# A gated layer with cross-attention: a new program with flat weights, raw int16 transposes, two PSUM regions and the up and down weights rounded on GpSimd

## The chip, the cores and the metric

The kernel runs on one core of one Trainium2 chip. The metric is the device time of one execution in microseconds (us); the median of three executions is 74.64 us. The core has a matrix engine (TensorE, PE in the rows; PEld is its weight load), a vector engine (VectorE, DVE), a scalar engine (ScalarE, ACT), a general engine (GpSimd, POOL) and a queue engine (SyncE, SP) that issues the DMAs. Each engine works through its own instructions in the order in which they are written, and stops at a semaphore wait until the count is there.

## The reference

Two sub-layers, both with fake quantisation. The scalars and zero points are inputs.

```
x = x + tanh(g_xattn) * matmul(fake_quant(layernorm(x)), fake_quant(ctx))   # x 2x256x512, ctx 2x512x512
y = layernorm(x)
yq = round(y * 127 / max|y| of its row) / (127 / max|y|)                     # bitlinear's input
wq = clip(round(w / mean|w|), -1, 1) * mean|w|                               # for w_gate, w_up, w_down
g = relu(yq @ wq_gate.T)**2 * (yq @ wq_up.T)                                 # 512 x 1376
out = x + tanh(g_ffn) * (quantised(g) @ wq_down.T)
```

The layer norm has no weights and uses eps 1e-5. mean|w| is over the whole weight matrix, so no column of a weight can be rounded before all of that matrix has been read and summed.

## The kernel before

The 512 rows of x are four tiles of 128 rows (t = 0 to 3; tiles 0 and 1 belong to batch 0, tiles 2 and 3 to batch 1). The hidden size 512 is four chunks of 128, the inner size 1376 eleven blocks of 128 (the last has 96). There is no scheduler: the order on each engine is the order of the code, and semaphores tie the engines together.

Front. The row statistics of x (L474), rounding of x to int16 (L531, L401) and clipping to bf16 (L540), transposes on PE (L796), copies to `p1t` (L552); ctx is rounded on ACT (L341) and POOL (L301) and clipped on DVE (L546). PE sums the columns of ctx (`sum_columns`, L814) and the rows of `p1t` (L823) for the zero points, and multiplies (`attend`, L832). ACT turns the column sums into a rest (L348), DVE and POOL add it to x (L565, L306), DVE adds the attention (L574).

Second norm. Statistics (L474), an inverse root refined by four small steps (`newton`, L509 to L512), centring on ACT (L357), the row maximum on DVE (L592), the scale, the rounding (L608, on DVE, f32 to f32 by adding a large constant), the transpose of the low f16 half (L806) and the copy to `x2t` (L614).

Weights. ACT sums the magnitudes of each piece (`sum_weights`, L335, three matrices, n = 0 gate, 1 up, 2 down), PE adds over partitions (`weight_total`, L839), DVE makes `wmean` and its inverse `winv` (L625, L629, L634). A third of each gate and up piece is rounded by POOL (L316), the rest by DVE (L641), the down weight wholly by POOL; DVE clips all (L648).

Products. `project(n, t)` (L856) writes three groups of 459 columns (the last 458) into a ring of five banks, in the order TURNS = gate 0, 1, 2, up 0, 1, gate 3, up 2, 3. ACT takes relu (L364) and square (L369, L374); DVE multiplies gate and up (`gated_product`, L716), takes the row maximum (L721) and makes a scale in three more small steps (L730, L734, L737). ACT rounds (L380; tile 3 on DVE, L771), PE transposes in two lots of 4 and 7 blocks (`turn_product`, L871), ACT copies to `prod_t` (L389), PE multiplies with the down weight (`down`, L886), DVE adds to x (L749), SP stores. PE's tail order is T0, up 3, D0 first lot, T1, D0 rest, D1, T2, D2 first lot, T3, D2 rest, D3 (T is a transpose, D a down product). Matmuls on a tile of zeros (L895) fill PE's pauses.

Of the kernel before, what the change touches and what calls it, by code (L numbers as in the profile page):

```python
# [22 lines left out]


def gated_layer(nc, x, ctx, w_gate_t, w_up_t, w_down_t, params, out):
    B, S, H = x.shape
    K = ctx.shape[1]
    I = w_gate_t.shape[1]
    T = B * S // P  # L40
    TB = S // P
    C = H // P
    KC = K // P
# [15 lines left out]
    WARM = [31, 12, 4, 4]


    out_part = [(t, 0, H) for t in range(T - 1)] + [(T - 1, 0, H // 2), (T - 1, H // 2, H)]


    down_part = [(0, 4), (4, 8), (8, NB)]

    with ExitStack() as stack:
# [26 lines left out]

        wg32 = sb("wg32", [P, C, I], F32)
        wu32 = sb("wu32", [P, C, I], F32)
        wd32 = sb("wd32", [P, NB, H], F32)
        wgq = sb("wgq", [P, C, I], BF16)
        wuq = sb("wuq", [P, C, I], BF16)
        wdq = sb("wdq", [P, NB, H], BF16)  # L100
        gated = sb("gated", [P, T, IP], F32)
# [11 lines left out]

        ln = sb("ln", [P, 2, 6, T], F32)
        amax = sb("amax", [P, T], F32)
        isx = sb("isx", [P, T], F32)
        gated_f = sb("gated_f", [P, T], F32)

        gq = sb("gq", [P, 3, T], F32)
        c_out = sb("c_out", [P, T], F32)  # L120
        part = sb("part", [P, 3, C], F32)
# [4 lines left out]

        VAR, ROOT, NEG_2_RSTD, SCALE, BIAS, STEP = range(6)  # L130

        P_MAX, P_INV, P_SCALE = range(3)

        ring = [psum(f"ring{i}", [P, 512], F32) for i in range(R)]
        bank_t = [psum(f"bank_t{i}", [P, 1024], F16) for i in range(2)]
        bank_o = psum("bank_o", [P, 512], F32)
        col_bank = [bank_o, ring[T]]
        row_bank = ring[T - 1]  # L140

        def turned(t, dt):

            return bank_t[t % 2][:].bitcast(dt)[:, 0:C * P]


        prm_in = sem("prm_in")
        x_in = [sem(f"x_in{t}") for t in range(T)]
        ctx_in = [sem(f"ctx_in{i}") for i in range(2 * B)]
        w_in = [[sem(f"w{n}_in{i}") for i in range(C if n < 2 else len(down_part))] for n in range(3)]  # L150
        out_done = sem("out_done")
        consts_ready = sem("consts_ready")
        zeros_ready = sem("zeros_ready")
        pool_step = sem("pool_step")
        tanh_ready = sem("tanh_ready")
        prm_ready = sem("prm_ready")
        dve_step = sem("dve_step")
# [8 lines left out]
        xq_ready = sem("xq_ready")  # L166
# [801 lines left out]
```

## Time and profile before

| what | us |
|---|---|
| median of three executions (74.54 to 74.69) | 74.64 |
| span of the profiled execution | 74.8 |
| busy PE / DVE / ACT / POOL in it | 60.4 / 59.4 / 49.3 / 20.5 |
| first gate product starts | 35.11 |
| `winv` of gate, up, down written at | 29.9, 40.5, 52.7 |
| last matmuls (17 of the down product) | 67.82 to 71.65 |

The span is from the first to the last instruction of the profiled execution. A row of a timeline gives the start, the busy time, the engine, the line and the operation, and in brackets the idle time of the engine before it with what ended it. Neighbouring DVE instructions overlap a little in these rows, so the distance from start to start is the time that one takes up.

### The profile page before, as it was taken

How to read it: one execution, taken by the hardware profiler on the slowest of the kernel's cores; microseconds unless marked ns; L12 is line 12 of the kernel's file. 1: busy time of each engine (PE TensorE's matmuls, PEld its weight loads, DVE VectorE, ACT ScalarE, POOL GpSimd, SP SyncE). 2: the span in 40 equal slices, each digit the busy share in tenths (PEclk: the TensorE clock that was granted, in tenths of full speed). 3: DMA queues.
4: the chain of work that ended last, by engine and by line, in shares of the span. 5: the costliest groups of instructions: out<-in, count | busy, mean ns of one | idle time of the engine just before them, and what ended most of it. 6: DMA issues, size and time to landing. Idle time of an engine off the chain costs nothing.

```text
span 74.8 us, 979 instructions
## 1 busy us (share of the span) xinstructions
PE 60.4 (81%) x309; PEld 28.7 (38%) x313; DVE 59.4 (79%) x154; ACT 49.3 (66%) x69; POOL 20.5 (27%) x33
## 2 busy tenths in 40 slices
PE   3999952689999704684999879799999999979930
PEld 1333412453444202241336435255446454545400
DVE  1039899982199997999975999998999999997440
ACT  3326159406859699959926997999899993773000
POOL 5600062500609200840001900000699900000000
PEclk9999999555799999555557999999999999999998
DMA  0589999999999999950000000000000000003334
GB/s 14 108 247 405 398 388 412 406 424 424 403 421 406 398 390 387 388 185 14 0 0 0 4 0 0 0 0 0 0 9 0 0 0 0 0 0 140 148 133 140
DMA packets 5124, 12.70 MB, mean 170 GB/s; under 512 B 544, under 2 KB 800, under 8 KB 5120
## 3 DMA queue, kind: packets, MB, share of 16 engines
q1 hardware_dynamic: 4976, 12.65, 45.1%
q8 instruction: 2, 0.03, 0.2%
q10 hardware_dynamic: 144, 0.00, 0.1%
q14 instruction: 2, 0.02, 0.1%
HBM read 11.60 MB, written 1.05 MB: 169 GB/s over the span
## 4 chain that ended last, share of the span: by engine, by line
DVE 42%; PE 34%; ACT 9%; DMA 6%; issue 4%; DVEq 1%; SPq 1%
PE ring L856 11%; PE ring L886 10%; DMA xs<-x 6%; DVE xq L608 5%; DVE gated L716 4%; DVE stats L474 4%; PE ring L832 4%; ACT wgq L335 4%; DVE wuq L641 3%; DVE wuq L648 2%; PE bank_t L871 2%; ACT gated L380 2%; PE bank_o L886 2%; PE bank_o L814 2%; PE bank_t L796 2%
## 5 line engine op out<-in xcount | busy, mean ns | idle before, releaser
L895 PE MATMUL ring<-zeros 128*128 128x512 bf16 x50 | 14.8, 457 | 1.4 <-DVE zeros L476 1.2
L856 PE MATMUL ring<-wgq,x2t 128*128 128x459 bf16 (+1 forms) x48 | 12.4, 417 | 1.2 <-DVE wgq L648 1.0
L856 PE MATMUL ring<-wuq,x2t 128*128 128x459 bf16 (+1 forms) x48 | 10.0, 357 | 0.4 <-DVE wuq L648 0.4
L316 POOL TENSOR_SCALAR wdq<-wd,winv 128x1024 int16<-128x1024 f32 (+1 forms) x6 | 7.0, 1192 | 10.0 <-DVE winv L634 10.0
L895 PEld LDWEIGHTS ring<-zeros 128*128 128x128 bf16 x51 | 5.6, 116 | 8.7 <-issue 3.7
L474 DVE BATCH_NORM_STATS2 stats<-xs 128x6 f32<-128x512 f32 x8 | 5.3, 686 | 4.0 <-DMA xs<-x 4.0
L364 ACT ACTIVATE gated<-ring 128x459 f32<-128x459 f32 (+1 forms) x12 | 6.4, 551 | 2.8 <-PE ring L856 2.6
L856 PEld LDWEIGHTS ring<-wgq,x2t 128*128 128x128 bf16 x48 | 5.2, 114 | 7.6 <-issue 2.5
L886 PE MATMUL ring<-wdq,prod_t 128*128 128x512 bf16 x32 | 7.4, 379 | 0.4 <-ACT prod_t L389 0.4
L716 DVE TENSOR_TENSOR gated<-ring,gated 128x459 f32<-128x459 f32 (+1 forms) x12 | 7.4, 623 | 0.0
L856 PEld LDWEIGHTS ring<-wuq,x2t 128*128 128x128 bf16 x48 | 4.6, 97 | 5.1 <-issue 0.9
L721 DVE TENSOR_REDUCE gq<-gated 128x1 f32<-128x1376 f32 x4 | 6.3, 1581 | 0.0
L306 POOL TENSOR_TENSOR xs<-xs,xq 128x512 f32<-128x512 f32 x3 | 3.8, 1270 | 6.9 <-ACT xq L348 6.9
L389 ACT ACTIVATE prod_t<-bank_t 128x512 bf16<-128x512 f16 (+1 forms) x7 | 4.8, 732 | 1.2 <-PE bank_t L871 1.1
L380 ACT ACTIVATE gated<-gated,round_c,gq 128x1376 f32<-128x1376 f32 x3 | 4.6, 1533 | 1.3 <-DVE gq L737 1.3
L335 ACT ACTIVATE wgq<-wg 128x1376 bf16<-128x1376 f32 x4 | 5.4, 1340 | 0.0
L335 ACT ACTIVATE wuq<-wu 128x1376 bf16<-128x1376 f32 x4 | 5.3, 1337 | 0.0
L335 ACT ACTIVATE wdq<-wd 128x2048 bf16<-128x2048 f32 (+1 forms) x3 | 5.3, 1760 | 0.0
L832 PE MATMUL ring<-ctxq,p1t 128*128 128x512 bf16 x16 | 5.0, 471 | 0.0
L301 POOL TENSOR_SCALAR ctxq<-ctx,inv_s,neg_d 128x1024 int16<-128x1024 f32 x2 | 2.7, 1350 | 8.2 <-DMA ctx<-ctx 8.2
L886 PEld LDWEIGHTS ring<-wdq,prod_t 128*128 128x128 bf16 x33 | 3.1, 97 | 4.0 <-issue 0.5
L316 POOL TENSOR_SCALAR wuq<-wu,winv 128x918 int16<-128x918 f32 x2 | 2.2, 1120 | 8.2 <-DVE winv L634 8.2
(106 smaller groups left out, 99.6 us busy)
## 6 DMA issues: line engine op xcount, KB each, us to landing
wg<-w_gate_t SPq DMA_DIRECT2D x4, 688.0 KB, 10.9
wu<-w_up_t SPq DMA_DIRECT2D x4, 688.0 KB, 15.7
ctx<-ctx SPq DMA_DIRECT2D x4, 512.0 KB, 7.2
wd<-w_down_t SPq DMA_DIRECT2D x2, 1024.0 KB, 22.3
xs<-x SPq DMA_DIRECT2D x4, 256.0 KB, 4.7
out<-xs SPq DMA_DIRECT2D x3, 256.0 KB, 2.0
wd<-w_down_t SPq DMA_DIRECT2D x1, 512.0 KB, 16.4
out<-xs SPq DMA_DIRECT2D x2, 128.0 KB, 1.8
```

Source lines behind the costliest of these rows:

```text
L316: last = g.tensor_scalar(dst[:, c:end, :], src[:, c:end, :], winv[:, n:n + 1], 0.0, ALU.mult, ALU.add)
L335: s.activation(dst, src, ACT.Abs, accum_out=part[:, n, i:i + 1]).then_inc(part_ready, 1)
L364: s.activation(gated[:, t, lo:hi], ring[turn_of(0, t, j) % R][:, 0:hi - lo], ACT.Relu).then_inc(relu_ready, 1)
L380: s.activation(gated[:, t, 0:I], gated[:, t, 0:I], ACT.Identity, bias=round_c[:], scale=gq[:, P_SCALE, t:t + 1]).then_inc(prod_rounded, 1)
L389: s.activation(prod_t[:, t % 2, lo:hi, :], bank_t[h][:, 0:(hi - lo) * P].rearrange("p (n q) -> p n q", q=P), ACT.Copy, bias=-F16_ZERO).the ...
L474: return mark(v.bn_stats(stats[:, m, t, :], xs[:, t, :]))
L716: v.tensor_tensor(gated[:, t, lo:hi], ring[turn_of(1, t, j) % R][:, 0:hi - lo], gated[:, t, lo:hi], ALU.mult).then_inc(prod_ready, 1)
L721: return mark(v.tensor_reduce(gq[:, P_MAX, t:t + 1], gated[:, t, 0:I], AX_X, ALU.max, apply_absolute_value=True))
L832: last = m.matmul(ring[t][:], p1t[:, c, t * P:(t + 1) * P], ctxq[:, t // TB, c, :], start=(c == 0), stop=(c == KC - 1))
L856: last = m.matmul(ring[turn % R][:, 0:hi - lo], x2t[:, c, t * P:(t + 1) * P], gu_q[n][:, c, lo:hi], start=(c == 0), stop=(c == C - 1))
L886: last = m.matmul(down_bank[t][:], prod_t[:, t % 2, i, :], wdq[:, i, :], start=(i == 0), stop=(i == NB - 1))
L895: m.matmul(bank[:], zeros[:, 0:P], zeros[:], start=True, stop=True)
```

## The change

It is a new program for the same reference, with the same tiles.

- **Inputs.** x and the scalars come in one tensor (`xin`), ctx and the weights in a layout already cut into partitions; each weight lands in five flat pieces, so `part` has five columns for each matrix. There is no DMA of ACT.
- **Front.** x is rounded to int16, its raw bits are transposed as bf16, and the clip is done in the copy from PSUM (L463). The statistics and the first rounding go by batch. DVE does the whole first norm, the rest and the residual of batch 0, tile by tile. The column rest of batch 1 is one ACT instruction (L362) that stands in ACT's order behind the first weight sum; POOL adds it (L257). ctx halves 0 and 1 are rounded on ACT, 2 and 3 on POOL.
- **Second norm.** Centring (L261) and rounding (L266) are on POOL; the scale is 127 over the maximum of the centred row, without the inverse root. The root is taken for all four tiles at once (L320) after the relus of tile 2, and enters only `isx` (L654).
- **Weights.** The groups are columns 1024 to 1376, 0 to 512, 512 to 1024. The gate weight is rounded on DVE, but for half a group on ACT (L366). The up weight is rounded wholly on POOL in six instructions (L291), the down weight in six (L299).
- **Products.** Two PSUM regions of three banks, one for even and one for odd tiles. PE does tiles 0 and 1 by group for gate, then gate 2, gate 3, up 0, 1, 2, T0, up 3, D0, T1, D1, T2, D2, T3, D3. All relus and squares of a tile precede the up products. The product is rounded into int16 (L339) and transposed in lots of 6 and 5 blocks. The scale has one small step less.
- PE's matmuls on zeros are 36 (16, 2, 10, 4, 4) instead of 51 (31, 12, 4, 4).

The core of the diff:

```diff
-            for n in range(3):
-                pool.wait_ge(winv_ready, n + 1)
-                for j in range(len(round_on[n])):
-                    if round_on[n][j] == "pool":
+            centre(0)
+            add_rest(2)
+            centre(1)
+            add_rest(3)
+            for t in range(TB):
+                round_x1(t)
+            for t in range(TB, T):
+                centre(t)
+            for t in range(TB, T):
+                round_x1(t)
+            for t in range(T):
+                add_token_rest(t)
+            pool.wait_ge(winv_ready, 2)
+            for j in range(G):
+                for h in range(2):
+                    last = g.tensor_scalar(half_piece(wuq, j, h).bitcast(I16), half_piece(wu32, j, h),
+                                           winv[:, 1:2], 0.0, ALU.mult, ALU.add)
+                last.then_inc(w_rounded_pool[1], 1)
...
+            act.wait_ge(col_sums, 2)
+            s.activation(col_rest[:], col_sum[1], ACT.Copy, scale=c_mid[:, 0:1]).then_inc(col_rest_ready, 1)
+            for i in range(1, NP):
+                sum_weights(0, i)
+            act.wait_ge(winv_ready, 1)
...
+            for j in range(G):
+                clip_up(j)
+            dve.wait_ge(dve_step, floor_done)
+            for k in range(G):
+                gated_product(0, k)
+            product_scale(0, [lambda: gated_product(1, 0), lambda: gated_product(1, 1)])
+            gated_product(1, 2)
+            weight_scale(2, [nothing, nothing])
```

ACT, between the column rest and the squares. The names: `wgq,part<-wg` and `wuq,part<-wu` are weight sums, `gated<-ring` and `gated<-reg` relus. Before:

```order
L348 ACTIVATE xq<-ring,tok_rest,c_mid 128x512 x2
L335 ACTIVATE wgq,part<-wg 128x1376
L355 ACTIVATE ln<-ln 128x2
L357 ACTIVATE xq<-xs,ln 128x512 x2
L335 ACTIVATE wgq,part<-wg 128x1376 x2
L335 ACTIVATE wuq,part<-wu 128x1376 x2
L355 ACTIVATE ln<-ln 128x2
L357 ACTIVATE xq<-xs,ln 128x512 x2
L335 ACTIVATE wuq,part<-wu 128x1376 x2
L364 ACTIVATE gated<-ring 128x459 x2
```

Now:

```order
L362 ACTIVATE col_rest<-reg,c_mid 128x512
L315 ACTIVATE wgq,part<-wg 128x1376 x2
L315 ACTIVATE wgq,part<-wg 128x896
L315 ACTIVATE wgq,part<-wg 128x480
L366 ACTIVATE wgq<-wg,winv 128x1024
L331 ACTIVATE gated<-reg 128x352 x2
L315 ACTIVATE wuq,part<-wu 128x1376
L331 ACTIVATE gated<-reg 128x512 x2
L315 ACTIVATE wuq,part<-wu 128x1376
L331 ACTIVATE gated<-reg 128x512 x2
L315 ACTIVATE wuq,part<-wu 128x1376
L331 ACTIVATE gated<-reg 128x352
```

The sums of the up weight stood ahead of the first relu; now they stand between the relus, behind an instruction that needs the gate weight's `winv`.

DVE, from the maximum of tile 0 to the maximum of tile 1 (`gq<-gated 128x1` and `g_max<-gated` are the maxima, `winv` the down weight's inverse mean). Before:

```order
L721 TENSOR_REDUCE gq<-gated 128x1
L625 TENSOR_REDUCE wmean<-bank_o 128x1
L730 TENSOR_SCALAR gq<-gq,gated_f 128x1
L629 TENSOR_SCALAR wmean<-wmean 128x1
L716 TENSOR_TENSOR gated<-ring,gated 128x459
L734 RECIPROCAL gq<-gq 128x1
L634 RECIPROCAL winv<-wmean 128x1
L716 TENSOR_TENSOR gated<-ring,gated 128x459
```

Now, at the same place:

```order
L680 TENSOR_REDUCE g_max<-gated 128x1
L674 TENSOR_TENSOR gated<-reg,gated 128x352
L683 TENSOR_SCALAR g_unit<-g_max,inv_f 128x1
L674 TENSOR_TENSOR gated<-reg,gated 128x512
L687 RECIPROCAL g_scale<-g_unit 128x1
L674 TENSOR_TENSOR gated<-reg,gated 128x512
L535 TENSOR_REDUCE wmean<-turn 128x1
L538 TENSOR_SCALAR wmean<-wmean 128x1
L541 RECIPROCAL winv<-wmean 128x1
L720 TENSOR_SCALAR k_down<-wmean,gates 128x1
L722 TENSOR_SCALAR f_down<-gated_f,k_down 128x4
L680 TENSOR_REDUCE g_max<-gated 128x1
```

The whole weight scale of the down matrix now stands behind the last product of tile 1.

PE, the tail (`bank_t` and `turn` are the transposes, `wdq,prod_t` the down products). Before:

```order
L886 MATMUL bank_o<-wdq,prod_t 128x512 x4
L871 MATMUL bank_t<-id_f,gated 128x128 x11
L886 MATMUL bank_o<-wdq,prod_t 128x512 x7
L886 MATMUL ring<-wdq,prod_t 128x512 x11
L871 MATMUL bank_t<-id_f,gated 128x128 x11
L886 MATMUL ring<-wdq,prod_t 128x512 x4
L871 MATMUL bank_t<-id_f,gated 128x128 x11
L886 MATMUL ring<-wdq,prod_t 128x512 x18
```

Now:

```order
L863 MATMUL reg<-wdq,prod_t 128x512 x11
L848 MATMUL turn<-id_bf,gq 128x128 x11
L863 MATMUL reg<-wdq,prod_t 128x512 x11
L848 MATMUL turn<-id_bf,gq 128x128 x11
L863 MATMUL reg<-wdq,prod_t 128x512 x11
L848 MATMUL turn<-id_bf,gq 128x128 x11
L863 MATMUL reg<-wdq,prod_t 128x512 x11
```

A transpose no longer has a down product of the tile before it standing behind it.

## Rows read from the trace of the kernel before

**Rows 1.** The page's first part: busy time, share, instructions of each engine.

```profile
PE 60.4 (81%) x309; PEld 28.7 (38%) x313; DVE 59.4 (79%) x154; ACT 49.3 (66%) x69; POOL 20.5 (27%) x33
```

**Rows 2.** The chain in order of time: start, length, what.

```profile
26.34 2.67 ACT wgq L335 x4
...
35.11 4.75 PE ring L856 x12
...
40.62 0.06 DVE winv L634
...
67.82 3.85 PE ring L886 x17
```

**Rows 3.** Timeline of DVE: start, busy us, line, operation, count.

```profile
10.34 0.91 DVE L525 TENSOR_SCALAR ln<-ln,neg_d 128x4 f32<-128x4 f32 x1
...
20.74 1.40 DVE L574 SCALAR_TENSOR_TENSOR xs<-ring,c_attn,xs 128x512 f32<-128x512 f32 x2
...
25.45 0.15 DVE L509 RECIPROCAL ln<-ln 128x2 f32<-128x2 f32 x1
...
37.38 1.27 DVE L592 TENSOR_REDUCE amax<-xq 128x1 f32<-128x512 f32 x2
...
44.10 1.17 DVE L641 TENSOR_SCALAR wuq<-wu,winv 128x1836 int16<-128x1836 f32 x1
...
45.32 1.18 DVE L648 TENSOR_SCALAR wuq<-wuq 128x1836 bf16<-128x1836 int16 x2
...
48.17 1.84 DVE L716 TENSOR_TENSOR gated<-ring,gated 128x459 f32<-128x459 f32 x3
50.04 1.59 DVE L721 TENSOR_REDUCE gq<-gated 128x1 f32<-128x1376 f32 x1
...
55.60 1.23 DVE L648 TENSOR_SCALAR wdq<-wdq 128x2048 bf16<-128x2048 int16 x1
...
63.31 1.59 DVE L721 TENSOR_REDUCE gq<-gated 128x1 f32<-128x1376 f32 x1
```

**Rows 4.** Timeline of POOL.

```profile
10.02 1.22 POOL L301 TENSOR_SCALAR ctxq<-ctx,inv_s,neg_d 128x1024 int16<-128x1024 f32 x1 [6.83 <-DMA ctx<-ctx]
12.62 1.49 POOL L301 TENSOR_SCALAR ctxq<-ctx,inv_s,neg_d 128x1024 int16<-128x1024 f32 x1 [1.39 <-DMA ctx<-ctx]
...
22.29 2.50 POOL L306 TENSOR_TENSOR xs<-xs,xq 128x512 f32<-128x512 f32 x2 [2.07 <-ACT xq L348]
...
52.96 7.04 POOL L316 TENSOR_SCALAR wdq<-wd,winv 128x1024 int16<-128x1024 f32 x6 [9.97 <-DVE winv L634]
```

**Rows 5.** Timeline of ACT.

```profile
21.43 1.45 ACT L348 ACTIVATE xq<-ring,tok_rest,c_mid 128x512 f32<-128x512 f32 x2 [1.24 <-PE ring L814]
...
35.38 1.34 ACT L335 ACTIVATE wuq<-wu 128x1376 bf16<-128x1376 f32 x1
...
36.84 0.55 ACT L364 ACTIVATE gated<-ring 128x459 f32<-128x459 f32 x1
...
58.78 1.54 ACT L380 ACTIVATE gated<-gated,round_c,gq 128x1376 f32<-128x1376 f32 x1 [0.17 <-DVE gq L737]
...
65.39 1.41 ACT L389 ACTIVATE prod_t<-bank_t 128x512 bf16<-128x512 f16 x2 [0.49 <-PE bank_t L871]
```

**Rows 6.** Timeline of PE.

```profile
12.64 0.81 PE L796 MATMUL bank_t<-id_bf,xq 128*128 128x128 bf16 x8 [2.19 <-DVE xq L540]
...
17.17 3.16 PE L832 MATMUL ring<-ctxq,p1t 128*128 128x512 bf16 x8
...
53.97 2.49 PE L856 MATMUL ring<-wuq,x2t 128*128 128x459 bf16 x12
56.30 0.78 PE L871 MATMUL bank_t<-id_f,gated 128*128 128x128 f16 x11
```

**Rows 7.** Windows of 1 us: busy us of PE, PEld, DVE, ACT, POOL; granted clock; DMA.

```profile
12.00:13.00 1.00, 0.36 (x6) 0.39 (x7) 1.00 (x4) 1.00 (x3) 0.38 (x1) 0.95 1.02 407
...
40.00:41.00 1.00, 1.00 (x6) 0.44 (x6) 0.85 (x8) 1.00 (x2) 0.22 (x1) 0.90 0.00 0
```

More of the change, by code:

```diff
@@ L320, in _ @@
+            pool.wait_ge(winv_ready, 3)
+            for lo, hi in down_part:
+                for n in range(lo, hi, 2):
+                    end = min(n + 2, hi)
+                    rows = slice(0, P if end < NB else LAST)
+                    last = g.tensor_scalar(wdq[rows, n * H:end * H].bitcast(I16), wd32[rows, n * H:end * H],
+                                           winv[rows, 2:3], 0.0, ALU.mult, ALU.add)
+                last.then_inc(w_rounded_pool[2], 1)
         @block.scalar
@@ L476, in _, with round_piece, clip_piece, nothing @@
+            def round_piece(src, dst, n):
+                dve.wait_ge(winv_ready, n + 1)
+                v.tensor_scalar(dst.bitcast(I16), src, winv[:, n:n + 1], 0.0, ALU.mult,
+                                ALU.add).then_inc(w_rounded[n], 1)
+            def clip_piece(dst, n):
+                return v.tensor_scalar(dst, dst.bitcast(I16), -1.0, 1.0, ALU.max, ALU.min)
+            def nothing():
+                pass
             v.memset(zeros[:], 0.0).then_inc(zeros_ready, 1)
-            for t in range(TB):
-                dve.wait_ge(x_in[t], 16)
-                stats_of(0, t)
@@ L651, in _, with var_23 @@
+            def var_23():
+                dve.wait_ge(dve_step, last[1])
+                var_of(0, b1)
+            newton(0, b0, [stats_3, moments_23, var_23, mids_scaled])
+            norm1_scale(b0)
             for t in range(TB):
                 round_x(t)
-            for t in range(TB):
-                clip_x(t)
+            step_of(b1)
+            dve.wait_ge(root_ready, 2)
+            newton(0, b1, [nothing, nothing, nothing, nothing])
+            norm1_scale(b1)
+            keep_p1t(0)
@@ L664, in _ @@
+            n = x1_stats(1)
+            x1_mean(1, n)
+            keep_p1t(2)
+            keep_p1t(3)
             clip_ctx(2)
             clip_ctx(3)
[L666 to L677 removed]
@@ L891, in keep_warm, with down @@
-            def keep_warm(bank, n):
+            def down(t):
+                if t < 2:
+                    pe.wait_ge(prod_ready[2], t + 2)
+                else:
+                    pe.wait_ge(prod_ready[3], t)
+                for i in range(NB):
+                    if i == lot[0][0] or i == lot[1][0]:
+                        pe.wait_ge(prod_t_ready[i // 6], t + 1)
+                    if t == 0 and i in (0, 4, 8):
+                        pe.wait_ge(wq_ready[2], i // 4 + 1)
+                    rows = slice(0, P if i < NB - 1 else LAST)
+                    last = m.matmul(down_bank[t], prod_t[rows, t % 2, i, :], wdq[rows, i * H:(i + 1) * H],
+                                    start=(i == 0), stop=(i == NB - 1))
+                last.then_inc(down_ready, 1)
```

978 lines of the change are left out of this document (488 added, 490 removed).

## The prediction

> **What bounds the kernel now.** First the page's totals: PE and DVE are each busy for some 60 of 75 us, ACT for 49, POOL for 20 [rows 1]. So no engine is full, and what matters is who waits for whom. The chain in order of time answers that: gate sums on ACT up to 29.0, the first gate product at 35.11, `winv` of the up weight at 40.6, and at the end a run of 17 down matmuls from 67.82 to 71.65 [rows 2]. The reader is to see two mean values that everything waits for (gate, up), and a tail set by PE. Between 44 and 66 DVE goes from rounding to product to maximum without a pause [rows 3]. The timelines then give the price of each kind of instruction, and the windows the clock [rows 3 to 7].
>
> **Prices.** DVE, start to start: residual or statistics of 512 columns 0.66 and 0.6 us; maximum of 512 0.6; rounding of 1836 columns 1.09, so 0.8 for 1408, 0.59 for 1024, 1.13 for 2048; clip of 1836 0.54, of 2048 0.59; product of 459 0.61 at most, of 512 0.6, of 352 0.43; maximum of 1376 1.5; small dependent steps 0.2 [rows 3]. POOL: 1.1 for 1024 columns, 1.27 for an addition of 512 [rows 4]; for a 512-column tensor-scalar the sixth down instruction shows at most 1.1 and, if it waited for DVE's clip, half; I take 0.6. ACT: 0.7 for a column rest, 1.33 for a sum of 1376 with its read, by size 0.93 for 896 and 0.58 for 480, 0.35 and 0.5 for relus, 1.5 for a product rounding, 0.8 for a copy of 768 columns [rows 5]. PE at the upper clock: 2.3 for a tile's gate product, 0.22 for a down matmul, 0.7 for 11 transposes [rows 2, 6]; at the lower level 0.43 for 512 columns (3.16 us for eight at 17.17 is a mean over both levels) [rows 6].
>
> **A lock between DVE and POOL.** L525, a 128x4 operation, took 0.91 us: it started at 10.34 and ended as POOL's rounding ended [rows 3, 4]. The clip at 55.60 took 1.23 instead of 0.6, in the middle of POOL's down rounding [rows 3, 4]. So I let a rounding, a clip or a small tensor-scalar of several columns wait for the end of POOL's running instruction (0 to 1.1 us each), and POOL for DVE's. The change moves much onto POOL, so this counts more than before. The Trainium skill says of this pair in "SBUF — State Buffer" (SBUF: two separate sides) that an operation in a two-port mode or one of POOL's holds it for its whole length and the other fully blocks; rows 3 and 4 agree. The ledger below uses the rows.
>
> **Step 1, to the attention.** The batch-wise first norm gives rounded x near 10.7 instead of 12.3. But DVE then does the second batch's small steps, and two of them meet POOL's ctx roundings, which start when ctx lands: POOL waited for halves 1 and 3 until 10.02 and 12.62, so half 2 is there near 11.3 and half 3 at 12.6 [rows 4]: free at 13.9 (12.1 without the lock). Two copies (0.86) and a clip (0.35) follow: column sums start at 15.2, against 15.9. The gain is 0.7. Twelve matmuls, eight at 0.43 [rows 6, 7], bring attention 0 to 18.8 and attention 1 to 20.1. DVE, one tile after the other (rest 0.66, residual 0.66, statistics 0.6, mean 0.35): the residual of tile 0 ends at 19.45, that of tile 1's mean at 22.7. Only then come the copies of tiles 2 and 3 and ctx clips 2 and 3: 24.3.
>
> **Step 2, ACT stands.** PE's second column sum can start at 24.0 and ends near 25.5 (24.9 at full clock, 25.8 at half). ACT has done one weight sum by 16.8 and waits for it: about 8.7 us idle. Column rest to 26.3, then 4.2 of gate sums: 30.5. Before: 29.0 [rows 2]. POOL adds the rest to tile 2 (1.27) ahead of centring tile 1: 28.25. Maximum and three small steps: 29.3. POOL's other addition and rounding: 30.2 and 30.85. PE, after attention 2 and 3, row sums and ten zero matmuls, is at 31.1; transposes and copies end at 32.35; DVE then has residual 3, statistics, mean (1.6) and the gate mean (0.55): `winv` at 34.5. Rounding and clip of 1408 columns (0.8 + 0.1 + 0.45 and a hand-over): first gate product at **36.1**, 1.0 later than before [rows 2]. The next groups are ready at 37.4 and 39.2. If POOL's 512-column operations cost 1.1 instead of 0.6, two on this path add 1.0; a clock that never falls takes 1.0 off. In "GPSIMD Engine Reference" (Elementwise — side-by-side cycle accounting) the Trainium skill has 512 elements measured at 769 ns; as an estimate by that page this step would be 0.3 later.
>
> **Step 3, the up mean.** ACT: half a rounding after `winv` to 35.7, then relus and up sums in turn. From 36.85: six relus (0.35 x 2 + 0.5 x 4), three sums (4.0), relu, sum, relu, sum (0.35 + 0.93 + 0.5 + 0.58), relu 0.5 and the root 0.1, with 0.3 of waits: 46.8. DVE waits for that root (tiles 2 and 3 were copied at 42.7) and then needs 1.1 for the steps and 0.55 for the mean: up `winv` at **48.5**. PE's gate 2 and 3 run 42.4 to 47.0 and hide under ACT. Before it was 40.6 [rows 2]: **7.9 later**. The up sums were finished before the first relu then (35.38 + 1.4) [rows 5].
>
> **Step 4, up weight and products.** POOL needs 2 x 0.82 + 4 x 1.1. Three clips wait for its running instruction and hold it: groups ready at 52.0, 54.6 and 56.5, 8.0 after `winv`; without any lock 7.1. Before it took 7.6, so splitting won nothing. DVE's clips stand ahead of all products: tile 0's products end 1.55 later at 58.05; before 50.0 [rows 3]. So we are at +8.0. From there DVE had 13.3 to the maximum of tile 3 (63.31) [rows 3]. Now: two maxima and nine products as before, 0.7 less for four scale steps with their hand-overs, but the down mean stands alone (0.8), `f_down` meets POOL's first instruction (1.0), and clip 0 meets another (1.0, before 0.65). 14.7, so maximum 3 starts at **72.75**. Down `winv` comes at 62.0 instead of 52.8; the last down clip ends at 72.75 too. ACT's down sums (5.8) end at 58.1 and hide.
>
> **Step 5, the tail.** D0 cannot end before the last clip and three matmuls: 73.5. Then each tile is T (six transposes with latency 0.5), ACT's copy (0.8), hand-over 0.15, and 11 down matmuls 2.45, one after the other: 3.9. Before, the first lot of D2 and the end of D2 stood behind transposes and covered them. 73.5 + 3 x 3.9 = 85.2. The rounding of tile 3 ends at 75.8 and hides under D1. From the last matmul to the end it is 74.8 - 71.65 = 3.1: **88.3** at full clock. PE has nothing but some eight down matmuls from 65.4 to 72.7. Before, PE was idle for 2.19 us up to 12.64, and in that same microsecond the granted clock began to fall from the upper level to half; the gate products from 35.11 took 0.40 each against 0.2 at 53.97, and the clock was back in the window from 40 to 41 [rows 2, 6, 7]. So part of D0, T1 and D1 probably run at the lower level: 0 to 2.8 more (11 + 3 matmuls at 0.21 less and cheap transposes). I take 1.4: **89.7**. The median stands 0.16 under the profiled span: **89.5**.
>
> **The sum against before**, by where it is lost: front and gate +1.0, up mean another +6.9 (of it 4.2 of gate sums after a wait, 5.5 of up sums among relus), up weight +0.1, products +1.4, tail from maximum 3 (73.5 - 72.75 + 11.7 + 3.1 + 1.4 = 16.95 against 11.5) +5.5. Sum 14.9; 74.64 + 14.9 = 89.5.
>
> **Rivals.** (A) *The gate products run at half clock too.* PE has about 2 us of pause before them, and before they took 0.40 each instead of 0.2 [rows 2, 6]. Then 24 matmuls cost up to 3 us more before PE catches up, ACT's relus shift, and the up mean is at 50.9: 92.0. For: the same pause sufficed once. Against: 18 zero matmuls and the transposes keep PE going.
> (B) *The locks do not bite where I put them.* Then 1.2 of step 1 is partly hidden anyway, 0.9 of step 4's up weight, 2.0 of the products and the slow tail go: 89.5 - 0.5 - 0.9 - 2.0 - 1.4 = 84.7. For: the meetings depend on some 0.5 us of phase. Against: POOL works without pause in both stretches.
> (C) *DVE's load decides, and it is faster.* DVE loses 4.1 us of rounding x, 2.3 of rounding up, 1 of clips, some small steps: 8 us less on an engine that never pauses from 44 to 66. If ACT could make its column rest early (it would need ctx clips 2 and 3 before 18) the gate and up sums would be done by 27 and 33, nothing of step 3 would remain, and the end would be 74.6 - 8 + 5.5 (tail) = 72. It decides from ctx clip 3 ending before about 18; the order on DVE puts nine large instructions ahead of it. Small.
> (D) *The tail hides itself*, ACT's copy being finished earlier and D starting sooner: the three transposes cost 0.7 instead of 1.45: 87.2. This is inside the range.
>
> **How the numbers follow.** Forecast with D 0.55, A 0.22, B 0.17, C 0.04, other 0.02 (the same as before to within noise has no case: 0.01). Bounds of the unknown costs: POOL's 512 operations +1.0, clock from -1.4 to +3.8, locks -3.4. The range to hold 8 in 10 is 84 to 94. A measurement of this kernel tells about 0.2% (0.15 us) from no change. Faster 0.05, same 0.01, slower 0.94.
>
> **What would show it.** In the changed profile: ACT idle for 8 to 9 us before `col_rest`; first gate product at 35 to 37; up `winv` at 47 to 51; POOL's up rounding for 6.6 to 8 us with nothing but clips on DVE after the small steps; down `winv` at 60 to 64; then T and D strictly in turn, 3.9 us for a tile, D1 perhaps 5. Wrong it would be if ctx clips 2 and 3 come by 18, if the up sums end before 42, or if D0 is finished before tile 3's maximum.

## The result, and the profile after

| | before | after |
|---|---|---|
| median time, us | 74.64 | 91.21 (90.84 to 91.57) |
| profiled span, us | 74.8 | 89.2 |
| first gate product, us | 35.11 | 35.07 |
| `winv` of up, of down, us | 40.5, 52.7 | 47.30, 62.55 |
| maximum of tile 3 starts | 63.31 | 72.20 |

After / before is 1.220, 95% interval 1.212 to 1.228: slower by 16.6 us, and 1.7 above the forecast of 89.5. One thing has to be known to read the times: a kernel's executions fall into a shorter and a longer group (before: 74.4 to 75.6 us with spans of 72.6 to 73.8 and a mean granted clock of 0.907 to 0.953, and 76.5 to 77.2 us with spans of 74.8 to 75.4 and 0.883 to 0.887), all times and ratios here are of the shorter group, and the profiled executions of before and of edits 2, 4, 5 and 8 are of the longer.

So the two spans differ by 14.4 only. The clock line of the page before, which has 40 slices of 1.87 us, shows PE at half clock in two stretches, from about 13 to 19 us and from 30 to 39 us; the second holds the first gate products.

```profile
PEclk9999999555799999555557999999999999999998
```

The totals and the clock line of the page after. Against [rows 1] PE's and DVE's busy time is nearly the same and POOL's is 7 us more; so most of the added time is waits.

```profile
PE 60.9 (68%) x293; PEld 27.5 (31%) x298; DVE 57.7 (65%) x151; ACT 45.4 (51%) x69; POOL 27.8 (31%) x39
...
PEclk9999755799859999999999955557999957999998
```

The chain in order of time answers to [rows 2]. It goes through ACT's root, the up `winv`, POOL's rounding and the last up clip, and then to PE's up products.

```profile
45.71 0.10 ACT ln L320
...
47.30 0.17 DVE winv L541
...
47.56 6.88 POOL wuq L291 x6
...
54.46 0.70 DVE wuq L549
```

ACT's timeline after (start, busy, and idle before in brackets), the counterpart of [rows 5]: idle for 8.27 us before the column rest, gate sums done at 29.2, relus from 35.87, the last up sum at 44.50 and the root at 45.56.

```profile
24.32 0.69 ACT L362 ACTIVATE col_rest<-reg,c_mid 128x512 f32<-128x512 f32 x1 [8.27 <-remote]
...
29.00 0.19 ACT L315 ACTIVATION_READ_ACCUMULATOR wgq<-wg 128x1 f32 x1
...
35.87 1.06 ACT L331 ACTIVATE gated<-reg 128x352 f32<-128x352 f32 x2 [1.32 <-PE reg L831]
...
44.50 0.64 ACT L315 ACTIVATE wuq<-wu 128x480 bf16<-128x480 f32 x1
...
45.56 0.24 ACT L320 ACTIVATE ln<-ln 128x4 f32<-128x4 f32 x1
```

DVE's timeline after, the counterpart of [rows 3]. To be seen: four instructions that ran beside a POOL instruction and took longer (0.98 and 1.09 where L449 and L452 took 0.22 and 0.23 for the first batch; 1.44 for a clip that takes 0.53; 1.09 for `f_down`, which edit 8 tests). Two small 128x4 steps between them, at 47.67 and 48.67, took 0.75 and 0.60. To be seen also: the wait for the root, and two waits for PE among the products.

```profile
11.00 0.98 DVE L449 TENSOR_SCALAR ln<-ln,inv_s 128x2 f32<-128x2 f32 x1
...
12.07 1.09 DVE L452 TENSOR_SCALAR ln<-ln,neg_d 128x2 f32<-128x2 f32 x1
...
45.84 0.18 DVE L430 RECIPROCAL ln<-ln 128x4 f32<-128x4 f32 x1 [3.76 <-ACT ln L320]
...
49.28 1.44 DVE L549 TENSOR_SCALAR wuq<-wuq 128x1408 bf16<-128x1408 int16 x1
...
55.07 1.11 DVE L674 TENSOR_TENSOR gated<-reg,gated 128x352 f32<-128x352 f32 x2
57.14 0.69 DVE L674 TENSOR_TENSOR gated<-reg,gated 128x512 f32<-128x512 f32 x1 [0.95 <-PE reg L831]
...
61.57 0.69 DVE L674 TENSOR_TENSOR gated<-reg,gated 128x512 f32<-128x512 f32 x1 [0.79 <-PE reg L831]
...
62.87 1.09 DVE L722 TENSOR_SCALAR f_down<-gated_f,k_down 128x4 f32<-128x4 f32 x1
63.86 1.57 DVE L680 TENSOR_REDUCE g_max<-gated 128x1 f32<-128x1376 f32 x1
...
67.17 0.68 DVE L549 TENSOR_SCALAR wdq<-wdq 128x2048 bf16<-128x2048 int16 x1
...
72.20 1.57 DVE L680 TENSOR_REDUCE g_max<-gated 128x1 f32<-128x1376 f32 x1
```

PE's timeline after, from the first gate product ([rows 2, 6] before). The gate products ran at the upper clock (24 in 5.16). PE's sum for the up mean (L804) came at 46.16, behind gate 2 and 3. The first 24 up products ran at half clock. Then T and D come in turn, with a wait for ACT's copy before D1, D2 and D3.

```profile
35.07 5.16 PE L831 MATMUL reg<-wgq,x2t 128*128 128x352 bf16 x24 [2.54 <-DVE wgq L549]
...
46.16 0.28 PE L804 MATMUL turn<-part,ones 128*128 128x5 f32 x2
50.77 1.17 PE L831 MATMUL reg<-wuq,x2t 128*128 128x352 bf16 x4 [4.33 <-DVE wuq L549]
52.48 1.89 PE L831 MATMUL reg<-wuq,x2t 128*128 128x512 bf16 x4 [0.54 <-DVE wuq L549]
55.21 6.32 PE L831 MATMUL reg<-wuq,x2t 128*128 128x512 bf16 x16 [0.84 <-DVE wuq L549]
...
71.21 2.93 PE L863 MATMUL reg<-wdq,prod_t 128*128 128x512 bf16 x7 [2.19 <-DVE wdq L549]
73.93 1.25 PE L848 MATMUL turn<-id_bf,gq 128*128 128x128 bf16 x11
75.77 2.54 PE L863 MATMUL reg<-wdq,prod_t 128*128 128x512 bf16 x11 [0.59 <-ACT prod_t L347]
78.15 0.78 PE L848 MATMUL turn<-id_bf,gq 128*128 128x128 bf16 x11
79.85 2.32 PE L863 MATMUL reg<-wdq,prod_t 128*128 128x512 bf16 x10 [0.93 <-ACT prod_t L347]
...
83.50 2.54 PE L863 MATMUL reg<-wdq,prod_t 128*128 128x512 bf16 x11 [0.71 <-ACT prod_t L347]
```

A window after (length; busy us of PE, PEld, DVE, ACT, POOL; granted clock; DMA): 0.50 of full speed over the up products. The same from 71 to 75, over the end of D0 and T1, has 0.57.

```profile
51.00:61.00 10.00, 8.62 (x23) 2.86 (x22) 6.01 (x10) 6.86 (x12) 3.43 (x3) 0.50 0.00 0
```

### The profile page after: what moved, and what is told of

It reads as the page before. It is cut to its first block, busy times and chain, and to the rows that moved or that the text cites. A ratio compares the mean times of both kernels' runs of the same rounds, so it can differ in the third digit from the quotient of the medians.

```text
span 89.2 us, 974 instructions
## 1 busy us (share of the span) xinstructions
PE 60.9 (68%) x293; PEld 27.5 (31%) x298; DVE 57.7 (65%) x151; ACT 45.4 (51%) x69; POOL 27.8 (31%) x39
## 4 chain that ended last, share of the span: by engine, by line
PE 33%; DVE 33%; ACT 13%; POOL 8%; issue 5%; DMA 4%; DVEq 1%
PE reg L863 12%; PE reg L831 9%; POOL wuq L291 8%; ACT wuq L315 6%; PE reg L794 5%; DVE stats L419 5%; ACT gated L331 4%; DMA xall<-xin 4%; DVE gated L674 4%; DVE g_max L680 4%; PE reg L781 3%; ACT prod_t L347 3%; DVE xall L489 3%; PE reg L869 2%; PE turn L848 2%
## 5 line engine op out<-in xcount | busy, mean ns | idle before, releaser
L831 PE MATMUL reg<-wuq,x2t 128*128 128x512 bf16 (+1 forms) x47 | 14.3, 465 | 5.8 <-DVE wuq L549 5.7
L863 PE MATMUL reg<-wdq,prod_t 128*128 128x512 bf16 (+1 forms) x43 | 11.3, 413 | 5.5 <-DVE wdq L549 3.3
L869 PE MATMUL reg<-zeros 128*128 128x512 bf16 x35 | 11.7, 484 | 1.2 <-DVE zeros L554 1.2
L831 PE MATMUL reg<-wgq,x2t 128*128 128x512 bf16 (+1 forms) x47 | 9.9, 357 | 2.6 <-DVE wgq L549 2.5
L347 ACT ACTIVATE prod_t<-turn 128x768 bf16<-128x768 int16 (+1 forms) x7 | 5.0, 762 | 12.4 <-PE turn L848 12.4
L299 POOL TENSOR_SCALAR wdq<-wd,winv 128x1024 int16<-128x1024 f32 (+1 forms) x6 | 6.7, 1135 | 8.4 <-DVE winv L541 8.4
L674 DVE TENSOR_TENSOR gated<-reg,gated 128x512 f32<-128x512 f32 (+1 forms) x12 | 7.4, 625 | 1.8 <-PE reg L831 1.7
L291 POOL TENSOR_SCALAR wuq<-wu,winv 128x1024 int16<-128x1024 f32 (+1 forms) x6 | 6.9, 1164 | 3.7 <-DVE winv L541 3.7
L331 ACT ACTIVATE gated<-reg 128x512 f32<-128x512 f32 (+1 forms) x12 | 6.3, 572 | 1.5 <-PE reg L831 1.3
L339 ACT ACTIVATE gq<-gated,g_scale 128x1376 int16<-128x1376 f32 x3 | 4.3, 1443 | 4.1 <-DVE g_scale L687 4.1
L680 DVE TENSOR_REDUCE g_max<-gated 128x1 f32<-128x1376 f32 x4 | 6.3, 1576 | 0.0
L794 PE MATMUL reg<-ctxq,p1t 128*128 128x512 bf16 x16 | 5.8, 528 | 0.2 <-issue 0.2
L315 ACT ACTIVATE wdq<-wd 128x1536 bf16<-128x1536 f32 (+2 forms) x5 | 5.7, 1193 | 0.0
L261 POOL TENSOR_SCALAR xc<-xall,neg_mean 128x512 f32<-128x512 f32 x4 | 2.8, 692 | 9.0 <-DVE neg_mean L499 9.0
```

The lines of the kernel that those rows point to most:

```text
L291: last = g.tensor_scalar(half_piece(wuq, j, h).bitcast(I16), half_piece(wu32, j, h), winv[:, 1:2], 0.0, ALU.mult, ALU.add)
L299: last = g.tensor_scalar(wdq[rows, n * H:end * H].bitcast(I16), wd32[rows, n * H:end * H], winv[rows, 2:3], 0.0, ALU.mult, ALU.add)
L315: s.activation(wq[n][rows, lo:hi], w32[n][rows, lo:hi], ACT.Abs, accum_out=part[rows, n, i:i + 1]).then_inc(part_ready[n], 1)
L331: s.activation(gated[:, t, lo:hi], reg[t % 2][:, lo:hi], ACT.Relu).then_inc(relu_ready[t], 1)
L347: s.activation(prod_t[:, t % 2, lo:hi, :], turn[h][:].bitcast(I16)[:, 0:(hi - lo) * P].rearrange("p (n q) -> p n q", q=P), ACT.Copy).then_ ...
L674: v.tensor_tensor(gated[:, t, lo:hi], reg[t % 2][:, lo:hi], gated[:, t, lo:hi], ALU.mult).then_inc(prod_ready[t], 1)
```

## The experiments

Theory: the new program loses by its order (ctx clips 2 and 3 late, weight sums among relus, the up rounding alone on POOL, T and D in strict turn), by half clock behind PE's pauses, and by locks between DVE and POOL. Rival: its contents cost the time (more work on POOL and PE whatever the order), so that undoing an order only uncovers the next wait. Edits 1 to 8 are each on the kernel after (91.21); 9 to 11 build on 7 and 8. "Block" times are from the profiled executions.

**1. The down product in two lots around the next transpose.** PE's order becomes D0 lot 1, T1, D0 lot 2, D1 lot 1, T2 and so on.

```diff
-            down(0)
+            down(0, 0)
             turn_product(1)
-            down(1)
+            down(0, 1)
+            down(1, 0)
             turn_product(2)
```

> The changed kernel with PE's tail order put back to an overlapped one: the transposes of tile t+1 stand between the two lots of down products of tile t. My theory (each of the three transposes leaves PE waiting for ACT's copy, 0.59, 0.93 and 0.71 us, and nothing covers it): from the first down matmul of the dense part (71.2) to the last 14.8 us become about 11.7, so 3.0 us less than the changed kernel, 88.2 us median. Rival (ACT's copies or the late down weight set the tail anyway): under 1 us.

Measured 89.13, ratio to before 1.192 (1.181 to 1.203): 2.1 less than after, where 3.0 was expected. Behind the wait for the clips (2.19) PE's rows have no wait left; from the start of the seven-matmul group to the last matmul it is 12.3 us (71.72 to 84.02) instead of 14.84 (71.21 to 86.05). Part of it still ran at half clock:

```profile
71.72 1.04 PE L864 MATMUL reg<-wdq,prod_t 128*128 128x512 bf16 x2 [2.19 <-DVE wdq L549]
72.55 1.38 PE L848 MATMUL turn<-id_bf,gq 128*128 128x128 bf16 x11
73.72 3.24 PE L864 MATMUL reg<-wdq,prod_t 128*128 128x512 bf16 x11
```

**2. ctx clips 2 and 3 ahead of the residuals of batch 0.**

```diff
             clip_ctx(1)
+            clip_ctx(2)
+            clip_ctx(3)
             dve.wait_ge(c_mid_ready, 2)
...
             keep_p1t(3)
-            clip_ctx(2)
-            clip_ctx(3)
```

> The changed kernel with the two clips of ctx halves 2 and 3 moved on DVE from behind tile 1's mean to directly behind the clips of halves 0 and 1, where DVE idles for 1.7 us. My theory (ACT's 8.3 us of idle before the column rest is this order): column rest at about 19.6 instead of 24.3, gate sums done at 24.6, POOL starts its additions at 20.4, first gate product at 32.4 instead of 35.1, everything behind it shifted by the same: 88.5 us. Rival (the statistics chain on DVE sets the gate anyway): under 1 us gained.

Measured 87.51, ratio 1.168 (1.154 to 1.183): 3.7 less, 1.0 more than expected. The column rest (after: 24.32, behind 8.27 idle) came 3.1 earlier, though 4.7 was expected, and the first gate product (35.07) 2.8 earlier, as expected. In this trace the gate products then ran partly at half clock (24 in 6.63). Its ACT and its PE:

```profile
21.20 0.69 ACT L362 ACTIVATE col_rest<-reg,c_mid 128x512 f32<-128x512 f32 x1 [5.03 <-remote]
```

```profile
32.29 6.63 PE L831 MATMUL reg<-wgq,x2t 128*128 128x352 bf16 x24 [2.65 <-DVE wgq L549]
```

**3. The up weight two thirds on DVE, one third on POOL.** POOL rounds piece 1 alone; DVE rounds pieces 0 and 2 (`round_piece` with n = 1) between its clips.

```diff
-            for j in range(G):
+            for j in (1,):
...
+            round_piece(piece(wu32, 1, 0), piece(wuq, 1, 0), 1)
+            dve.wait_ge(w_rounded[1], 1)
+            clip_piece(piece(wuq, 1, 0), 1).then_inc(wq_ready[1], 1)
+            round_piece(piece(wu32, 1, 2), piece(wuq, 1, 2), 1)
```

> The changed kernel with the up weight's first and last group rounded on DVE and only the middle one on POOL, as before did it. My theory (6.9 us of POOL, then the last clip, is the serial chain): last up group ready at about 52.5 instead of 55.1, 2.5 us less in all, 88.7 us. Rival (DVE was as slow because of the lock, before needed 7.6 us for the same): no gain. A further 1 us would come if PE's shorter pause kept the clock up.

Measured 90.46, ratio 1.208 (1.192 to 1.223), an interval that overlaps after's: the total is inconclusive, and the 2.5 expected is missed. The block is not: from the up `winv` to maximum 1 it is 14.57 us (47.99 to 62.56) instead of 16.56, although locks stretch DVE's roundings (2.13 for 2048 columns beside POOL). It was given back in the tail (17.8 from maximum 3 to the end against 17.0, D1 now at half clock: 3.10) and 0.7 in the front, which the edit doesn't touch.

**4. Nineteen zero matmuls in PE's pause before the up products.**

```diff
             weight_total(1)
+            pe.wait_ge(relu_ready[2], 2)
+            keep_warm(19)
```

> The changed kernel with 19 matmuls on zeros in PE's pause of 4.3 us before the up products; no data changes. My theory (the up products ran at half clock from 51 to 61, and DVE waited 0.95 and 0.79 us for them): granted clock stays at the upper level, DVE's two waits vanish, 1.7 us less, 89.5 us. Rival (POOL's rounding alone sets this stage): same time.

Measured 90.70, ratio 1.209 (1.196 to 1.221): 0.5 less where 1.7 was expected, and the interval again overlaps after's. In the block the theory holds: 15 up products took 3.36 where 16 took 6.32, both of DVE's waits for PE went, and from the third clip to maximum 1 it is 7.54 us (57.02 to 64.56) against 9.40. So half clock cost 1.9 there. The profiled execution gave that away before: its first gate product came 1.4 later (36.49), and its gate products, partly at half clock (24 in 6.29), put the up `winv` another 1.2 later.

```profile
57.78 3.36 PE L831 MATMUL reg<-wuq,x2t 128*128 128x512 bf16 x15 [1.69 <-DVE wuq L549]
```

**5. Three up sums moved into ACT's idle time before the gate `winv`**, the rest and PE's total left where they were; **6. all up sums, the root and PE's total early.**

```diff
+            for i in range(3):
+                sum_weights(1, i)
             act.wait_ge(winv_ready, 1)
...
             turn_x1(3)
+            weight_total(1)
```

(The first three lines are edit 5; edit 6 has also the last two sums behind `gate_relu(1, 0)`, the root behind `gate_relu(1, 2)`, and PE's total as shown.)

> The changed kernel with three of the five up sums moved on ACT into its wait of 4.2 us before the gate weight's inverse mean; PE's order is kept. My theory (behind ACT's late sums PE's own order is the next bound: the up total stands behind gate 3, which ends at 46.2): the up inverse mean at about 47.0 instead of 47.3, so 0 to 0.5 us gained, about 91 us. Rival (ACT alone sets it): 4 us gained, 87.2 us.

> All five up sums ahead of or between the first relus, the root behind the relus of tile 1, and PE's up total directly behind the transposes of tiles 2 and 3. My theory: up inverse mean at about 43.2 instead of 47.3, all behind it as before: 4 us gained, 87.2 us, more if PE's pause and the half clock vanish with it (gate 2 and 3 now fill it: another 1.5). Rival (the moved ACT work delays relus and so gate 2 and 3 and the squares): under 2 us.

Edit 5's four executions took 89.58, 91.15, 91.27 and 92.18, so its total settles nothing. Edit 6 measured 87.28 (ratio 1.166, 1.158 to 1.174), 3.9 less. From first gate product to up `winv`: after 12.2, edit 5 12.3, edit 6 9.7 (35.46 to 45.13). Edit 5's stretch doesn't settle it either, as its gate products ran partly at half clock (24 in 6.20, against 5.16). After's own rows do: PE's up total started at 46.16 and DVE used it at 46.92, and in edit 5, where DVE took it as soon as it was there, `winv` (48.21) came 0.7 behind its start (47.51). So with the sums moved alone `winv` could come 0.4 earlier at most (an estimate from these rows), as PE's gate products of tiles 2 and 3 are the next bound. Sums, root and PE's total have to move together.

```profile
42.75 0.36 PE L803 MATMUL turn<-part,ones 128*128 128x5 f32 x2 [0.34 <-issue]
...
48.60 0.77 PE L830 MATMUL reg<-wuq,x2t 128*128 128x352 bf16 x4 [0.83 <-DVE wuq L548]
```

These are PE's rows of edit 6. Of its 3.9 about 1.3 is the clock: PE paused 0.83 instead of 4.33 before the up products, and 16 of them took 5.04 instead of 6.32. In edit 6, `winv` came 1.9 later than expected, since PE ran the gate products partly at half clock (24 in 6.50) and two small steps met POOL (0.47 and 0.64).

**7. Edits 1, 2, 3 and 6 together.**

> All four orders together: ctx clips early, up sums, root and total early, up weight split between DVE and POOL, overlapped tail. My theory (the losses lie in series on one chain): 2.7 + 4 + 2 + 1.7 (clock) + 2.5 less, median 78 us (76 to 80), still slower than the kernel before. Rival (they hide behind each other, for example in the down sums on ACT): above 82 us.

Measured 78.44, ratio 1.048 (1.038 to 1.057), near the 78 expected. By themselves the four gave 2.1 + 3.7 + 0.8 + 3.9 = 10.5; together they give 12.8. PE has fewer pauses, and the clock over the whole span is 0.911 instead of 0.863; that the extra 2.3 is the clock is likely but not shown. What was left was again order: the up `winv` at 41.16 stood behind the root although its sum was there, and D0 stood 2.19 for the down clips.

**8. `f_down` ahead of the down `winv`**, so that it runs before POOL starts.

```diff
-            weight_scale(2, [nothing, nothing])
...
             k_done = mark(v.tensor_scalar(f_down[:], gated_f[:], k_down[:, 0:1], None, ALU.mult))
+            dve.wait_ge(dve_step, k_done)
+            v.reciprocal(winv[:, 2:3], wmean[:, 2:3]).then_inc(winv_ready, 1)
```

> The changed kernel with the 128x4 operation that makes f_down moved ahead of the down weight's inverse mean, so that it can no longer meet POOL's rounding; POOL starts some 0.3 us later. My theory (a lock between DVE and POOL): this operation takes 0.2 instead of 1.09 us, the next row maximum starts 0.6 to 0.8 earlier measured from the last product of tile 1. Rival (the operation is slow for another reason): still about 1.1. In the total 0.6 us, near the spread between runs.

```profile
63.47 0.23 DVE L726 TENSOR_SCALAR f_down<-gated_f,k_down 128x4 f32<-128x4 f32 x1
```

0.23 instead of 1.09; from the last product of tile 1 to the maximum 1.56 us instead of 2.29: the lock cost 0.7. The total was 87.73 (1.175, 1.163 to 1.188), 3.5 less, of which this mechanism explains 0.7. In its trace the clock gave 1.0 on the path behind the up products (16 in 4.70 instead of 6.32; third clip to maximum 1 in 7.68 instead of 9.40, 0.7 of it the lock) and 1.4 in the tail (D0's seven matmuls took 1.96, at full clock, instead of 2.93, T1 0.78 instead of 1.25), and took 1.3 in the gate products (24 in 6.50 instead of 5.16), which stand before anything that the edit touches:

```profile
35.52 6.50 PE L837 MATMUL reg<-wgq,x2t 128*128 128x352 bf16 x24 [2.54 <-DVE wgq L549]
...
71.20 1.96 PE L869 MATMUL reg<-wdq,prod_t 128*128 128x512 bf16 x7 [2.19 <-DVE wdq L549]
```

Why the clock stayed up in one place and not in the other is not settled.

**9. Both means earlier still**, on top of 7 and 8: ACT ends the up sums at 31.7 and puts two down sums between the relus; PE adds the up sums behind the first gate group and the down sums before the last group of up 2; DVE makes the up `winv` right behind the gate clips; POOL rounds its third of the up weight ahead of its token rests. Part of the edit:

```diff
+            for i in range(4):
+                sum_weights(1, i)
             act.wait_ge(winv_ready, 1)
...
+            weight_scale(1, [nothing, nothing])
             x1_scales(2)
...
                 project(0, 1, k)
+                if k == 0:
+                    weight_total(1)
```

> All four undone parts of the version with everything in it, and in addition both weight means earlier and f_down ahead of the down winv. ACT sums the fourth piece of the up weight ahead of its rounding and the fifth behind it, so that all up sums end near 32.2; PE adds them behind the first gate group; DVE makes the up winv right behind the gate clips, ahead of the maxima of tiles 2 and 3; POOL rounds its third of the up weight ahead of the token rests. ACT makes the first two down sums between the relus and the last three ahead of square 2; PE adds them before the last group of up 2. Theory (the order in which sums stand among relus and DVE's small steps is what made the means late): up winv at 35.3 instead of 41.16, up products of tile 0 done near 46 instead of 50.1, down winv at 49.5 instead of 53.83, last matmul ends near 69.3 instead of 73.5: median 75 (73.5 to 77), the same as before within its uncertainty. Rival (PE is already the bound: 24 gate matmuls from 31.69, then gate 2, gate 3 and all up products in one row leave no room): up winv comes early, but the first up product still starts at 43 and the down clips or the products end no earlier than 1.5 us before: 77.5 to 79.

Measured 76.60, ratio 1.017 (1.010 to 1.024). The up `winv` came at 35.13 as expected, but down `winv` at 53.22 instead of 49.5: the first product only started at 47.26 (1.2 of it because DVE's small steps of the root met POOL's token rests, as edit 10 shows), and the down mean stood behind the last product. The rival had part of it: the first up product started at 44.12.

**10. POOL's token rests held back until the first product; the down mean one product earlier.**

```diff
+            pool.wait_ge(prod_ready[0], 1)
             for t in range(T):
                 add_token_rest(t)
```

> The version with the early means and two more moves. POOL starts its token rests only when DVE has made its first product, so that DVE's small 128x4 steps of the root no longer stand beside POOL (they took 0.45, 0.63 and 0.63 where 0.16 and 0.17 are the free ones). And the down mean stands ahead of the last product of tile 1 instead of behind it. Theory (locks and the place of the down mean are what is left): the first product starts at 46.1 instead of 47.26, the down winv comes near 51.3 instead of 53.22, the last matmul ends at 70.0 instead of 71.69: median 75.0 (74.3 to 75.7), the same as before or a little less. Rival (PE and ACT are next: the down sums end at 50.1 and the third group of up 0 comes at 47, so DVE only waits elsewhere): the down winv comes after 52 and the median is 76 or more.

Measured 76.54, ratio 1.019 (1.012 to 1.025): nothing gained. The first product did start 1.2 earlier (46.08), and those locks were gone (below). But the rival held: DVE now waited 0.43 us for PE's down total, the first down clip met POOL (1.12 instead of 0.74), and so the clip that the second part of D0 waits for came 0.1 earlier only. DVE's wait of edit 10, then the second part of D0 in edit 9 and in edit 10:

```profile
51.08 0.16 DVE L724 TENSOR_REDUCE wmean<-turn 128x1 f32<-128x5 f32 x1 [0.43 <-PE turn L815]
```

```profile
60.69 0.60 PE L874 MATMUL reg<-wdq,prod_t 128*128 128x512 bf16 x2 [2.19 <-DVE wdq L547]
```

```profile
60.55 0.60 PE L875 MATMUL reg<-wdq,prod_t 128*128 128x512 bf16 x2 [0.42 <-DVE wdq L548]
```

Something else changed without costing time. Behind the same pause of 2.55 us PE now ran the last up products at half clock and D0 began 1.6 later, but PE still had to wait 0.42 for the clip. PE's transposes of tile 0 and up 3, first of edit 9, then of edit 10:

```profile
54.01 0.79 PE L858 MATMUL turn<-id_bf,gq 128*128 128x128 bf16 x11 [2.55 <-ACT gq L339]
54.64 2.49 PE L841 MATMUL reg<-wuq,x2t 128*128 128x352 bf16 x12
```

```profile
54.47 0.89 PE L859 MATMUL turn<-id_bf,gq 128*128 128x128 bf16 x11 [2.55 <-ACT gq L340]
55.15 4.11 PE L842 MATMUL reg<-wuq,x2t 128*128 128x352 bf16 x12
```

**11. The last third of the down weight (blocks 8 to 10) rounded on ACT, all down clips ahead of maximum 2, up 3's first group ahead of T0.**

```diff
             round_product(0)
+            act.wait_ge(winv_ready, 3)
+            s.activation(wdq[:, 8 * H:10 * H].bitcast(I16), wd32[:, 8 * H:10 * H], ACT.Copy, scale=winv[:, 2:3])
...
             clip_down(0)
+            clip_down(1)
+            clip_down(2)
             product_scale(2, [lambda: gated_product(3, 0), lambda: gated_product(3, 1)])
```

> The version before this one (early means, late token rests), with three changes for the down weight: ACT rounds the last third of it (two instructions, behind its rounding of product 0), so POOL rounds four parts instead of six; DVE makes all three down clips ahead of the maximum of tile 2, where two of them stood behind it; and PE does the first group of up 3 ahead of T0, in its pause of 2.55 us. Theory (the down weight's readiness and the order behind it hold the tail, whose matmuls then run without a pause): all down clips done near 58 instead of 61.6, D0 with T1 inside it by 60 instead of 61.2 and T1 on its own, T3 near 65.5 instead of 67.3, last matmul ends at 69 instead of 71.6: median 74.2 (73.5 to 75), faster than before by 0.5 to 2%. Rival (the maximum of tile 3 bounds the tail: DVE's load between first product and it is unchanged, and ACT's copies of T0 are 1.8 later): D3 cannot end before maximum 3 + 2.2 of scale and rounding + T, copy and 11 matmuls, which is 68.5 here, so any delay of maximum 3 takes the gain back; then 75.5 to 76.5.

Measured 74.52, ratio to before 0.991 (0.987 to 0.996), before taking 75.17 beside it: 16.7 less than after, and 0.9% below before. D0 waits 0.35 us and no longer 2.19:

```profile
57.48 1.45 PE L882 MATMUL reg<-wdq,prod_t 128*128 128x512 bf16 x6 [0.35 <-DVE wdq L552]
...
66.33 3.62 PE L882 MATMUL reg<-wdq,prod_t 128*128 128x512 bf16 x16
```

The same computation in the same tiles and pieces takes 91.21 or 74.52 by its order and by who rounds two thirds of the up weight and a third of the down weight. Edits 1, 2 and 6 change order alone (and with it the clock) and gave 9.7 of the 16.6 one by one, so the rival (contents) is refuted as the main cause. It is not refuted for the rest: POOL's share of the rounding is part of the contents, edit 3 put two thirds of the up weight at 2.0 us of its block, and no run has every order put right with POOL still rounding both weights.

## Why the prediction was right or wrong

By spans, where the 14.4 us went (forecast in brackets): to the first gate product 0.0 (+1.0); from there to the up `winv` +6.8 (+6.9); to the first product +0.1 (+0.1); from it to maximum 3 +2.0 (+1.4); from maximum 3 to the end +5.5 (+5.5). The other 2 us of the 16.6 are time that the profiled execution of before lost and its median doesn't have. Where it lost them no trace shows in full. Part is likely this: the up total stood behind 12 gate products that took 4.75 at half clock [rows 2] where 12 took 2.49 at 53.97 [rows 6], and DVE waited for it:

```profile
40.12 0.16 DVE L625 TENSOR_REDUCE wmean<-bank_o 128x1 f32<-128x4 f32 x1 [1.26 <-PE bank_o L839]
```

- **Step 1.** Held, a size off. The two meetings with POOL came (11.00, 12.07), but DVE was free at 13.06 instead of 13.9, and column sums started at 14.20.
- **Step 2.** Held in its mechanism: ACT idle for 8.27 (8.7), gate sums at 29.2 (30.5), product at 35.07 (36.1). The 1.0 less is the earlier start of step 1. `winv` came even 1.3 earlier (33.20 for 34.5), but the rounding of 1408 columns took 1.08 from start to start where 0.8 was taken. POOL's 512-column operation took 0.69, between the 0.6 taken and the 0.769 that the Trainium skill has in "GPSIMD Engine Reference" (Elementwise — side-by-side cycle accounting).
- **Step 3.** Held: ACT's root 45.56 (46.7), `winv` 47.30 (48.5), 12.2 us behind the first gate product (12.4 forecast). Edits 5 and 6 add what the step had hidden under ACT: PE's gate 2 and 3 end only just before, so ACT alone is not the bound. The good size is partly luck: in edits 1, 4 and 8, whose code is the same up to there, the gate products ran partly at half clock (24 in 6.22, 6.29 and 6.50) and `winv` came 13.4, 13.4 and 13.5 behind the first of them; in edit 3, with 5.16, it was 12.2 again.
- **Step 4.** Last up clip 7.8 behind `winv` (8.0). The products' term came to 2.0 instead of 1.4, and that it is this near is luck, as its parts were wrong. The up products ran at half clock, which the step did not have (edit 4: 1.9 us). Without that, in edit 4's trace, first product to maximum 3 is 15.28 against 15.14 before, so the parts that the step did have come to 0.1 and not to 1.4: clip 0 took 0.68 and paid no lock of 1.0, and the rest is open. `f_down` took the 1.0 given (edit 8: 0.7 of it on the path).
- **Step 5.** The slow tail was put at 1.4: D0's seven and T1 took 2.93 and 1.25, where edit 8's, at full clock, took 1.96 and 0.78: 1.4. A tile from T to T took 4.2 and 3.9 (3.9). Edit 1 shows that covering the copies gives 2.5.
- **The last step failed.** The span was forecast at 89.7 and measured at 89.2, but "the median stands 0.16 under the profiled span" set a median beside an execution that it doesn't belong to. In every execution of this study the device time is 1.7 to 1.9 us above the span (after: 90.95 and 89.2). That puts the median 1.9 us above what the step gives: the step's span of 89.7 would have become 91.5. The sum beside it, 74.64 + 14.9, has the same fault: 14.9 was worked out from the longer span of 74.8 and added to the median of shorter executions.
- **Rivals.** A (half clock in the gate products) did not come in the profiled execution, 24 in 5.16, but in part it did in edits 1, 4 and 8 (step 3). Its mechanism came also 15 us later, in the up products. B (no locks) is refuted for step 1, the first up clip and `f_down`, and holds for the first down clip (0.68). C needed the ctx clips early; edit 2 shows that this is worth 3.7, far from the 17 that the rival claimed. D (copies hide) did not come: PE waited 0.59, 0.93 and 0.71.

## What to carry to other kernels

When a program is rewritten, follow each mean or scale that everything waits for, and ask on every engine what stands ahead of the instructions that make it; two clips that stood too late cost 2.8 us at the first gate product, and sums among relus, with PE's total behind gate products, 2.6 at the up `winv`. Move all instructions of such a chain together: sums alone could have gained 0.4. Keep device time and span apart, and compare medians only with an execution whose place among the others is known.

## What the runs showed of the hardware that was not expected

- The locks show best in the small 128x4 steps of the root. In edit 9 they stand beside POOL's token rests, in edit 10 nothing runs on POOL (DVE's timeline of each):

```profile
44.20 0.45 DVE L431 TENSOR_TENSOR ln<-ln 128x4 f32<-128x4 f32 x1
44.67 0.63 DVE L434 TENSOR_TENSOR ln<-ln 128x4 f32<-128x4 f32 x1
```

```profile
44.24 0.16 DVE L432 TENSOR_TENSOR ln<-ln 128x4 f32<-128x4 f32 x1
44.44 0.16 DVE L435 TENSOR_TENSOR ln<-ln 128x4 f32<-128x4 f32 x1
```

An instruction that takes 0.16 us alone takes up to 0.63 beside POOL's of 0.68 (the four token rests took 2.70 in edit 10). The Trainium skill's "SBUF — State Buffer" (SBUF: two separate sides) names operations with two SBUF inputs beside those in a two-port mode as ones that take this lock against a POOL operation that reads SBUF; these rows agree. One row doesn't fit: before, a 128x4 TENSOR_TENSOR at 10.15 took 0.16 although POOL's rounding is recorded from 10.02 [rows 4]; whether that record starts too early is open.

- PE's clock after a pause could not be told from the pause: behind 2.55 us it was full in edit 9 (12 matmuls in 2.49) and half in edit 10 (4.11), behind 2.19 us half in the kernel after and full in edit 8, and behind 2.54 us full in the kernel after (24 in 5.16) and partly half in edit 8 (6.50). In the traces of edits 3 and 4 such stretches took back 0.8 of 2.0 and 1.2 of 1.9 us. What decides it stays open.
